# A four-layer scan kernel: the next layer's vectors move from the head to the middle of SyncE's transfer list, and the state's chunks one entry later

**Profiler page.** How to read it: one execution, slowest core, us unless ns; L and a number is a source line. 1 busy time by engine, 2 the same in 40 slices (tenths; PEclk the granted TensorE clock), 3 DMA queues, 4 the chain that set the end, 5 groups by cost and what they waited for, 6 DMA issues and landing times. The chain is left out here.

```text
span 4671.0 us, 41476 instructions
## 1 busy us (share of the span) xinstructions
PE 3097.4 (66%) x12610; PEld 2225.7 (48%) x12610; DVE 3594.2 (77%) x3372; ACT 1507.4 (32%) x2663; POOL 1741.5 (37%) x1110
## 2 busy tenths in 40 slices
PE   7676773754768757858758759758767328665554
PEld 5455552533546545646536537536546216233232
DVE  6999998268888888888888888887887752655564
ACT  5444442143443343343343443343353310000000
POOL 0000000036565565565565566565565650000000
PEclk9888886876878878879879879879889658555555
DMA  6554543264576567567567568567557526999999
GB/s 290 204 226 191 238 183 139 91 179 110 134 206 179 144 184 198 134 186 206 137 185 209 137 168 224 140 164 214 154 145 197 121 63 227 422 423 423 423 423 397
DMA packets 249935, 982.82 MB, mean 210 GB/s; under 512 B 16320, under 2 KB 85440, under 8 KB 235408
## 3 DMA queue, kind: packets, MB, share of 16 engines
q1 hardware_dynamic: 172960, 654.67, 38.4%
q0 software_dynamic: 42992, 174.98, 18.7%
q10 hardware_dynamic: 33792, 151.00, 7.8%
HBM read 640.54 MB, written 184.32 MB: 177 GB/s over the span
## 5 line engine op out<-in xcount | busy, mean ns | idle before, releaser
L1199 DVE TENSOR_TENSOR_SCAN st<-dA,work_ps 128x1152 f32<-128x1152 f32 x384 | 980.7, 2554 | 229.9 <-DMA xy<-st 83.9
L821 PE MATMUL mm_ps<-us,wring 128*128 128x288 f32 x3072 | 790.4, 419 | 433.9 <-DMA wring<-outw_dram 240.3
L990 ACT ACTIVATE dA<-xy,neg_a 128x256 f32<-128x256 f32 x1536 | 651.6, 497 | 944.9 <-DVE st L1199 888.4
L821 PEld LDWEIGHTS mm_ps<-us,wring 128*128 128x128 f32 x3072 | 600.8, 197 | 620.4 <-DVE us L1209 159.9
L763 POOL TENSOR_TENSOR st<-st,bc 128x1152 f32<-128x1152 f32 x288 | 803.0, 2788 | 175.3 <-DVE st L1199 174.5
L821 PE MATMUL mm_ps<-hid,wring 128*128 128x288 f32 x2304 | 623.6, 433 | 116.9 <-DVE zs L1224 79.2
L370 PE MATMUL sums<-xb,st_con 128*128 128x288 f32 x2048 | 535.4, 427 | 205.5 <-DMA xb<-x_dram 205.5
L821 PEld LDWEIGHTS mm_ps<-hid,wring 128*128 128x128 f32 x2304 | 465.6, 205 | 273.9 <-issue 87.9
L370 PEld LDWEIGHTS sums<-xb,st_con 128*128 128x128 f32 x2048 | 410.1, 201 | 330.4 <-issue 211.8
L1394 DVE TENSOR_TENSOR xa<-xa,acc 128x1152 f32<-128x1152 f32 x256 | 336.4, 1350 | 271.4 <-DMA xa<-x_dram 257.2
L1183 DVE TENSOR_TENSOR work_ps<-bc,work_ps 128x1152 f32<-128x1152 f32 x384 | 521.5, 1358 | 8.7 <-DVE work_ps L1178 1.3
(11 more groups left out here) (159 smaller groups left out, 3831.4 us busy)
## 6 DMA issues: line engine op xcount, KB each, us to landing
xb<-x_dram SPq DMA_DIRECT2D x64, 2304.0 KB, 14.0
xa<-x_dram SPq DMA_DIRECT2D x64, 2304.0 KB, 49.2
out_dram<-xa ACTq DMA_DIRECT2D x64, 2304.0 KB, 32.8
wring<-outw_dram SPq DMA_DIRECT2D x128, 768.0 KB, 5.4
xy<-st POOLq DMA_DIRECT2D x144, 576.0 KB, 5.7
wring<-inp_dram SPq DMA_DIRECT2D x96, 768.0 KB, 4.8
odd<-st POOLq DMA_DIRECT2D x120, 576.0 KB, 5.5
wring<-pe_dram SPq DMA_DIRECT2D x48, 1024.0 KB, 5.2
```

The source lines that it names most:

```text
L821: ins = pe.matmul(mm_ps[:, k, 0:TOK], lhs(n), rhs(n), start=(n == 0), stop=(n == ksteps - 1))
L990: ins = act.activation(v, d, func, bias=bias, scale=neg_a[:, h, a:a + 1])
L1199: dve.tensor_tensor_scan(st[:, n % NST, :], dA[:, n % NDA, :], drive_ps, 0.0, ALU.mult, ALU.add).then_inc(scanned, 1)
```

**Starting point.**

| what | value |
|---|---|
| time, median of 3 | 4666.48 us |
| profiled execution, its time | 4672.68 us |
| its span | 4671.0 us |
| PE (TensorE matmul) busy | 3097.4 us, 66% |
| DVE (VectorE) busy | 3594.2 us, 77% |
| ACT (ScalarE) busy | 1507.4 us, 32% |
| POOL (GpSimd) busy | 1741.5 us, 37% |
| vec transfers | 8 |
| out weight transfers, 768 KB each | 128, 5.4 us median to landing |

**Reference program.**

```python
for l in range(4):
    p = group_norm(x, 32).reshape(B, C, 3, 8, 3, 4).mean((3, 5))   # 9 tokens of 2048
    t = layer_norm(tokens(p) @ pe_w + pe_b) * ln_g + ln_b          # 768
    xs, z = split(t @ in_w)                                        # 2 x 1536
    u = silu(depthwise_conv3(xs) + conv_b)
    d, Bp, Cp = split(u @ xproj_w)                                 # 48, 16, 16
    delta = softplus(d @ dt_w + dt_b)
    y = (scan(delta, A, Bp, Cp, u) + u * D) * silu(z)
    x = x + bilinear_resize((y @ out_w).reshape(B, C, 3, 3), 24, 12)
```

**Change tried.** The load of `vec` with its wait for `yhat_ready` becomes a function of its own. In the `MIDDLE` slots it is called at entry 8 of the list (the weights of out 6) and no longer at entry 2 (out 0); in the first two slots it goes to the list's head. In `state_upto` the comparison with the steps is strict, so that a chunk's store and the following load come one entry later where an entry's step equalled the limit.

```diff
+VEC_CHUNK = 8
...
                     load_pr(h, 0)
                     load_pr(h, 1)
-                    if t.back is not None:
-                        after(yhat_ready, FREE + s - 1)
-                    src = vec_d[t.front] if isinstance(t.front, int) else vec_d[bass.ds(t.front, 1)].rearrange("a p n -> (a p) n")
-                    sp.dma_start(vec[:, h, :], src).then_inc(vec_full, 16)
+
+            def load_vec(t, s, h):
+
+                if t.back is not None:
+                    after(yhat_ready, FREE + s - 1)
+                src = vec_d[t.front] if isinstance(t.front, int) else vec_d[bass.ds(t.front, 1)].rearrange("a p n -> (a p) n")
+                sp.dma_start(vec[:, h, :], src).then_inc(vec_full, 16)
...
-                    if ("store", c) not in done and step >= CHUNK_STEP[c]:
+                    if ("store", c) not in done and step > CHUNK_STEP[c]:
...
-                    if ("next", c) not in done and step >= SUM_STEP[c]:
+                    if ("next", c) not in done and step > SUM_STEP[c]:
...
                 if plan is FIRST:
                     load_first(t, s, h)
+                if plan in (FIRST, SLOT_0):
+                    load_vec(t, s, h)
                 for n, e in enumerate(plan.chunks):
                     kind, i = e
+                    if n == VEC_CHUNK and plan is MIDDLE:
+                        load_vec(t, s, h)
                     if n == 2 and t.here is not None:
                         spread(t.s, t.h)
```

**Effect.** The kernel now needs 0.63% less time.

The kernel after takes 4636.58 us (median of 4 runs, 4630.64 to 4641.77) against 4665.65 us for the kernel before (4 runs, 4659.95 to 4669.15): a ratio of 0.9937, 95% interval 0.9924 to 0.995, or 29 us less. Lines of `kernel.py` behind the change have moved by 8: L1067 is now L1075, L1085 L1093, L1209 L1217, L821 L829.

A forecast was written before the change was run, and what follows sets the result against it. In the middle slots VectorE's stream was taken to set the pace, held up by TensorE at a slot's head. From 4666 us, 6 x 3.5 = 21 us less and 0 for the chunks gave 4645 us, 8 times in 10 between 4626 and 4664.

The forecast's parts named there:

- The weights of out 0, asked for before the operand is there, let TensorE start earlier.: At the head of a middle slot, earlier weights shorten VectorE's idle 4.73 us before out 0, by 3.5 us a slot.
- If the weights come early enough, TensorE starts with the operand.: At out 0, weights not held behind the queue let TensorE start with the operand; VectorE's idle 4.73 us bounds the gain.
- the other case: If the 768 KB queued ahead go first, taking 2.5 us at 308 GB/s, TensorE starts at about 3158.1, saving 2.6 us.
- What VectorE gains there it mostly keeps.: VectorE waits for out products 14.8 us in a slot, so it mostly keeps the 3.5 us gained before out 0.
- Nothing is counted for the chunks one entry later.: In the middle slots, stores and loads move behind one more block of weights; with some steps of slack each, 0 us.
- The slower side, 27 us by late transfers.: One late chunk in each of six slots, 4.5 us each, earlier weights lost: 4693 us; slower by over 0.2%: 0.10.
- a term of 21 us: The earlier weights of out 0 over six middle slots, 6 x 3.5 = 21 us.

**Why the prediction was right in its time and wrong in its cause.**

**The main cause of the measured 29 us** is that VectorE's operations with two operands in SBUF run into GpSimd's less often and so are stretched less: the time over their shortest fell from 196.6 us in 98 operations to 166.5 us in 85. The time in question is that of the six middle slots, in each of which one half of the batch is scanned and 16 products of the other half, out 0 to out 15, are added back to the state. There VectorE's busy time fell from 1822.17 to 1793.95 us, 28.2 of the 29.4 us by which these slots are shorter, while its idle time stayed (354.57 and 353.35 us); this is one execution of each kernel, and executions of one kernel differ by more than 10 us. It comes from the state's chunks: moved one entry later alone, they give 4638.42 us against 4666.14 (ratio 0.9949), with 31.0 us less busy time. Where GpSimd's multiplication is cut to 8 of 1152 columns, so that there is next to nothing to run into, VectorE's busy time is the same with and without the change and the change makes the kernel slower, 4479.59 us against 4421.49. That run also changes GpSimd's own pace, so its 58 us are not the cost within the real kernel; that the gain does not survive without the collisions is what it shows.

The Trainium skill, SBUF — State Buffer, section "Who interferes with whom", says that a VectorE instruction with two inputs in SBUF contends with a GpSimd instruction that reads SBUF. The same page of the Trainium skill, section "SBUF: two separate sides", says that whichever of the two starts first keeps the ports that they share for its whole instruction, and that the other is blocked. The trace agrees that one stands still: the addition of two SBUF tiles took 3.20 us when begun within GpSimd's multiplication, ending 1.23 us after it, and 1.36 us without one; the addition of a product in PSUM to an SBUF tile took 427 to 456 ns in all its 128 executions. That it is the second to start is not seen throughout: 17 of the 98 stretched operations begin, by their records, up to 0.34 us before the operation of GpSimd for whose end they stand still.

Point by point:

- *The weights of out 0, asked for before the operand is there, let TensorE start earlier.* Right in direction. VectorE's wait before out 0 fell from 4.73 to 2.66 us in the sixth slot, and by 1.7 us a slot over all six (28.5 to 18.5 us). The term was put at 3.5 us in a slot; with the vectors moved alone VectorE's idle time fell by 14.0 us in six slots, 2.3 each.
- *If the weights come early enough, TensorE starts with the operand.* This step failed, and so did the start at about 3158.1, 2.6 us earlier, that it gave for the other case. The weights did land 0.5 us before the operand, but the start is bound by the bank of PSUM that the product is written to: TensorE was released by VectorE's read of an earlier product and started 4.45 us after the operand, where it had been 5.10. In the trace of the kernel before the same read starts 1.2 us ahead of TensorE, so the small room could be read there. Most of the 2 us came from the product itself, which took 7.55 us from its start to VectorE's addition and not 8.96, at a granted clock of 0.81 in place of 0.68. (The 308 GB/s by which the weights were timed is one slice; the mean up to 3155 us is 288, 2.7 us and not 2.5.)
- *What VectorE gains there it mostly keeps.* It failed in part: with the vectors moved alone the kernel took 4658.40 us against 4666.14, 8 us and not 21; VectorE's busy time rose by 5.4 us against the 14.0 us of waiting, and its stretched operations by 5.2.
- *Nothing is counted for the chunks one entry later.* This is the step that was most wrong: they carry nearly the whole result, 28 us by the medians of the run with them alone. The forecast weighed only whether the chunks would be late for VectorE. It did not look at the transfers that stood behind them (the weights of out 7 before, and after the change those of the z products, which are next in SyncE's list), nor at VectorE's busy time, which it took as fixed.
- *The slower side, 27 us by late transfers.* Its mechanism is there: the chunk's bytes delay the next weights, and VectorE's wait for out 8 went from at most 0.6 to between 2.9 and 6.6 us. But the wait for out 7, up to 5.0 us, went away against it, and in sum VectorE's waits for the out products stayed as they were (108.9 and 110.9 us in the six slots).

So 4645 us was forecast from a term of 21 us that measured 8, with 0 for a term that measured 28; the sum came within 9 us of 4636.58, inside the range, by errors of opposite sign, which is luck. The parts measured alone make 35 us and the whole change 29, so they do not simply add.

What stays open is why the chunks' stores and loads have to move together. The loads alone gave 5 us (4659.21 against 4664.65), the stores alone nothing (4665.84 against 4662.07). In their traces VectorE's busy time in the six slots is less in either case, by 17.5 and 22.3 us; with the stores alone 13.6 us of it were lost again to waiting, and the trace of the loads alone was 7 us faster than its median. Both shift the moments at which GpSimd's own accumulating transfers end, and with them when it multiplies by C; that this phase decides how many of VectorE's operations are caught is argued from the timelines and was not tested by itself.

**What to carry to other kernels.**

Split a change of time into busy and idle of the engine that sets the pace before looking for the wait that went away: here the idle time was level and the same 3372 instructions had become faster. Before counting on an earlier start, look at what else must be done by then: the weights of out 0 came in time, and a read 3.9 us behind the operand still set the start. Where a transfer moves in a queue, look at what stands behind it at the old and at the new place: 1728 KB ahead of the weights of out 7 cost VectorE up to 5 us there, and one entry later up to 6.6 us at out 8. Leaving the state's 576 KB at the old entry and moving only the 1152 KB of the residual's sums took both waits away, with 4634.35 us against 4664.65 and without the vectors' move.

**What was not expected of the hardware.**

VectorE's stretched operations are counted as busy time in the profile: 196.6 us over their shortest in the six slots, some 11% of its 1822.17 us, and no wait is shown for them.

TensorE's clock came back sooner in the kernel after. Over the first out product, after 35 us without work in both kernels, the granted clock (the third value from the right; then DMA share and GB/s) was 0.68 before and 0.81 after: the lower of its two levels, 1.2 GHz, over the first 5.7 us before and the first 2.8 us after, then the upper one, 2.4 GHz. These are the windows from its start to VectorE's addition, before and then after:

```profile
3160.69:3169.65 8.96, 8.96 (x25) 0.68 0.47 117
```

```profile
3131.56:3139.11 7.55, 7.55 (x25) 0.81 0.41 78
```

The following product had the full clock in both. No run here shows what made the difference.
